# Four value jobs and two query cuts move from the cross-attention stage into the folding stage

**Profile.** How to read it: one execution, slowest core, us unless ns; L and a number is a source line. 1 busy time by engine, 2 the same in 40 slices (tenths; PEclk the granted TensorE clock), 3 DMA queues, 4 the chain that set the end, 5 groups by cost and what they waited for, 6 DMA issues and landing times. The chain is left out here.

```text
span 822.5 us, 12183 instructions
## 1 busy us (share of the span) xinstructions
PE 755.3 (92%) x4329; PEld 393.8 (48%) x4329; DVE 620.3 (75%) x1107; ACT 427.4 (52%) x879; POOL 149.9 (18%) x170
## 2 busy tenths in 40 slices
PE   8874887999999999999999998899868999999997
PEld 5431232333223333222333231287547888888886
DVE  4899687888998899999898760067614778778786
ACT  1552463676667776657777867822123333333353
POOL 2564000000000000000000000013141455555520
PEclk9986797999999999999999998999999999999999
DMA  7796321120000000000440000030001222222103
GB/s 209 207 266 202 87 76 39 33 59 27 1 2 2 1 2 2 1 2 0 158 142 1 2 0 2 3 110 1 0 1 41 80 81 80 80 80 80 40 1 103
DMA packets 27152, 47.32 MB, mean 58 GB/s; under 512 B 6112, under 2 KB 23008, under 8 KB 26336
## 3 DMA queue, kind: packets, MB, share of 16 engines
q1 hardware_dynamic: 25184, 43.94, 17.8%
q10 hardware_dynamic: 1920, 2.75, 1.2%
HBM read 38.16 MB, written 8.39 MB: 57 GB/s over the span
## 5 line engine op out<-in xcount | busy, mean ns | idle before, releaser
L486 DVE TENSOR_REDUCE part_max<-psum 128x1 f32<-128x512 f32 (+3 forms) x560 | 341.4, 669 | 55.0 <-PE psum L672 50.0
L591 ACT ACTIVATE probs<-psum 128x512 f32<-128x512 f32 (+3 forms) x640 | 293.7, 539 | 155.5 <-PE psum L697 154.5
L672 PE MATMUL psum<-k_stack,q_stack 96*128 96x512 bf16 (+4 forms) x640 | 214.9, 364 | 18.6 <-DVE psum L472 11.2
L697 PE MATMUL psum<-q_stack,k_stack 98*128 98x512 bf16 (+4 forms) x640 | 202.3, 357 | 13.1 <-DMA q_stack<-shift 11.3
L709 PE MATMUL psum<-probs,v_all 128*17 128x512 f32 (+3 forms) x1280 | 149.7, 540 | 0.3
L672 PEld LDWEIGHTS psum<-k_stack,q_stack 96*128 96x128 bf16 (+1 forms) x640 | 60.1, 99 | 171.9 <-DVE part_max L486 121.5
L697 PEld LDWEIGHTS psum<-q_stack,k_stack 98*128 98x128 bf16 (+1 forms) x640 | 60.9, 99 | 94.3 <-ACT probs L591 39.2
L1471 PE MATMUL psum<-ctx_part,qc_part 128*128 128x512 f32 (+1 forms) x384 | 84.7, 371 | 5.0 <-POOL qc_part L1253 4.1
L877 POOL MEMSET eps<- 128x4 f32 x1 | 0.1, 102 | 459.6 <-POOLq L273 459.6
L1545 PE MATMUL psum<-v_parts,p_part 128*128 128x512 f32 (+3 forms) x416 | 76.9, 341 | 0.0
L1471 PEld LDWEIGHTS psum<-ctx_part,qc_part 128*128 128x128 f32 x384 | 67.3, 192 | 18.9 <-issue 4.9
(11 more groups left out here) (140 smaller groups left out, 681.6 us busy)
## 6 DMA issues: line engine op xcount, KB each, us to landing
mask<-in_mask SPq DMA_DIRECT2D x16, 800.5 KB, 4.4
pieces<-k_stack SPq DMA_DIRECT2D x24, 256.0 KB, 5.0
q_stack<-pieces SPq DMA_DIRECT2D x24, 256.0 KB, 4.2
k_stack<-pieces SPq DMA_DIRECT2D x24, 256.0 KB, 4.7
x_sb<-in_x SPq DMA_DIRECT2D x4, 512.0 KB, 8.9
out<-x_sb SPq DMA_DIRECT2D x8, 256.0 KB, 2.2
q_stack<-in_ctxT SPq DMA_DIRECT2D x1, 1601.0 KB, 11.1
probs<-in_cos ACTq DMA_DIRECT2D x4, 256.0 KB
```

The lines of the kernel that those rows point to most:

```text
L486: nc.vector.tensor_reduce(part_max[:, h:h + m, r, c:c + 1], src, axis=AX_X, op=ALU.max).then_inc(m_read, 1)
L591: nc.scalar.activation(probs[:, s % 2, h, col:BLK], s_bank[h][:, col:BLK], ACT.Exp, scale=ATTN_SCALE).then_inc(exp_done, 1)
L672: last = nc.tensor.matmul(out, q_stack[b][0:rows, g * G + h, r * P:(r + 1) * P], k_stack[c][0:rows, g * G + h, 0:keys], start=True, stop=True)
L697: nc.tensor.matmul(s_bank[h][:, col:BLK], k_stack[s // TPB][0:rows, g * G + h, (s % TPB) * P:(s % TPB + 1) * P], q_stack[b][0:rows, g * G ...
```

**Timings so far.**

| what | us |
|---|---|
| median of 3 runs (lowest, highest) | 825.88 (825.82, 826.51) |
| the profiled execution: its own time, and its span | 824.24, 822.5 |
| self-attention stage, by the timeline | 0 to 532.4 |
| folding stage | 533.1 to 604.9 |
| cross stage | 605.2 to the end |
| TensorE busy over the span | 755.3 (92%) |
| TensorE's granted clock, mean; at 580:585; at 605:610; at 610:615 | 0.961; 0.66; 0.87; 0.79 |
| one tile's scores in the loop, by the chain of waits | 2.81 (12 instructions) and 1.98 or 1.99 (12) |
| first tile: scores taken 614.51, maximum ready 618.57, exponential's sum read | 620.34 |
| loop, from one tile to the next | 10.8 |

**Task.**

```python
def _L0_xattn_ref(q, k, v, mask, Wq, bq, Wk, bk, Wv, bv, Wo, bo):
    Q = q @ Wq.T + bq
    K = k @ Wk.T + bk
    V = v @ Wv.T + bv
    d_k = Q.shape[-1]
    e = jnp.einsum('bsd,btd->bst', Q, K) / jnp.sqrt(jnp.float32(d_k))
    MASK_FILL = jnp.float32(-2 ** 15)
    e = jnp.where(mask == 0, MASK_FILL, e)
    a = jax.nn.softmax(e, axis=-1)
    y = jnp.einsum('bst,btd->bsd', a, V)
    return y @ Wo.T + bo
...
x = x + _L0_xattn_ref(_layernorm(x, axis=-1), ctx_1024, ctx_1024, mask_BxSxS2_ik1, ...)
```

**Change tried.** Value jobs 0 to 3 of the seven are computed in the folding stage, placed in `ORDER` between the queries, each in a PSUM bank of its own (those of `a_bank` and `y_bank`, which are free by then). ScalarE and VectorE cut them there. The query pieces of the first two tiles are cut in the folding stage too: the high piece behind query 0's copy on ScalarE, the low one at the end of GpSimd's program. "sum" and "norm" 3 stand elsewhere in the list. In the cross stage jobs 4 to 6 are left, in banks 6, 7 and 5, with no wait between them, and the wait for all values' low pieces moves from ahead of the loop to ahead of the first tile's transposes. `qc_parts` and five semaphores are created a level further out.

```diff
@@ fold
-             ("output", 3), ("norm", 2), ("job", 5), ("job", 6), ("query", 0), ("query", 1), ("sum", 0),
-             ("query", 2), ("norm", 3), ("query", 3)]
+             ("output", 3), ("norm", 2), ("job", 5), ("job", 6), ("query", 0), ("sum", 0), ("value", 0),
+             ("norm", 3), ("value", 1), ("query", 1), ("value", 2), ("query", 2), ("value", 3), ("query", 3)]
...
+            for h in range(2):
+                pool.wait_ge(qc_high, h + 1)
+                nc.gpsimd.tensor_tensor(qc_parts[1][:, h, :, :], x2_t[:, :, 0, h * P:(h + 1) * P],
+                                        qc_parts[0][:, h, :, :].bitcast(F32), ALU.subtract).then_inc(qc_low, 1)
...
+            for n in range(V_EARLY):
+                j = V_JOBS[n][0]
+                dve.wait_ge(v_high, n + 1)
+                nc.vector.tensor_tensor(v_parts[:, j:j + 2, 1, :], v_bank[n].rearrange("p (m e) -> p m e", m=2),
+                                        v_parts[:, j:j + 2, 0, :].bitcast(F32), ALU.subtract).then_inc(v_low, 1)
...
+                if tb == 0:
+                    act.wait_ge(n_copied, in_n.index(("query", 0)) * EC + EC)
+                    for h in range(2):
+                        nc.scalar.activation(qc_parts[0][:, h, :, :], x2_t[:, :, 0, h * P:(h + 1) * P],
+                                             ACT.Copy).then_inc(qc_high, 1)
+
+            def value(n):
+                j = V_JOBS[n][0]
+                act.wait_ge(v_ready, n + 1)
+                nc.scalar.activation(v_parts[:, j:j + 2, 0, :], v_bank[n].rearrange("p (m e) -> p m e", m=2),
+                                     ACT.Copy).then_inc(v_high, 1)
...
+            def value(n):
+                pe.wait_ge(w_copied, 4)
+                pe.wait_ge(a_copied, NB * EC)
+                pe.wait_ge(x_added, NB * 2)
+                for m, j in enumerate(V_JOBS[n]):
+                    for k in range(EC):
+                        last = nc.tensor.matmul(v_bank[n][:, m * E:(m + 1) * E], ctx_t[:, k, j * P:(j + 1) * P],
+                                                keep["w_vo"][:, k, :], start=k == 0, stop=k == EC - 1)
+                last.then_inc(v_ready, 1)
@@ cross
-    v_bank = [banks(psum, 6), banks(psum, 7)]
+    v_bank = {4: banks(psum, 6), 5: banks(psum, 7), 6: banks(psum, 5)}
...
-            for h in range(2):
-                lower_query(h, h)
...
-            for h in range(2):
-                src = queries[:, :, 0, h * P:(h + 1) * P]
-                nc.scalar.activation(qc_parts[0][:, h, :, :], src, ACT.Copy).then_inc(qc_high, 1)
-            for n, tiles in enumerate(V_JOBS):
+            for n in range(V_EARLY, len(V_JOBS)):
...
-                if n == 1:
-                    exponential(0, 0)
+            exponential(0, 0)
...
                 pe.wait_ge(exp_done, i + 1)
+                if isinstance(i, int) and i == 0:
+                    pe.wait_ge(v_low, len(V_JOBS))
...
-            for n, tiles in enumerate(V_JOBS):
-
-                if n >= 2:
-                    pe.wait_ge(v_low, n - 1)
-                for m, j in enumerate(tiles):
+            for n in range(V_EARLY, len(V_JOBS)):
+                for m, j in enumerate(V_JOBS[n]):
...
-            pe.wait_ge(v_low, len(V_JOBS))
             pairs(pe, body)
```

More of the change, by code:

```diff
@@ L57, with keys_of @@
 X_SCALE = float(DH) ** -0.5
+V_JOBS = [range(j, min(j + 2, S2_TILES)) for j in range(0, S2_TILES, 2)]
+V_EARLY = 4
+def keys_of(j):
+    return P if j < S2_TILES - 1 else S2_TAIL
 X_FILL = -(2.0 ** 15) / X_SCALE
@@ L794, in fold @@
     x2_t, row_fill, w_tern = keep["x2_t"], keep["row_fill"], keep["w_tern"]
+    v_parts, v_ready, v_high, v_low = keep["v_parts"], keep["v_ready"], keep["v_high"], keep["v_low"]
+    qc_parts, qc_high, qc_low = keep["qc_parts"], keep["qc_high"], keep["qc_low"]
     front = front_views(keep["q_stack"])
@@ L821, in fold @@
     w_bank = [banks(psum, 6), banks(psum, 7)]
+    v_bank = a_bank + y_bank
     sum_at = w_bank[1][:, E:E + 1]
@@ L999, in query @@
                                          bias=bias_c[:, c:c + 1]).then_inc(n_copied, 1)
+                if tb == 0:
[8 more added lines that the diff above has]
+                                     ACT.Copy).then_inc(v_high, 1)
             for c in range(EC):
                 nc.scalar.activation(ctx_parts[0][:, c, 0:S2], ctx_t[:, c, :], ACT.Copy).then_inc(ctx_high, 1)
-            steps = {"turn": turn_attn, "norm": turn_norm, "query": query,
+            steps = {"turn": turn_attn, "norm": turn_norm, "query": query, "value": value,
                      "job": lambda n: take(n) if n >= 2 else None,
@@ L1087, in total @@
                 nc.tensor.matmul(sum_at, ones[:, :], abs_sum[:, :], start=True, stop=True).then_inc(abs_everywhere, 1)
-            steps = {"turn": turn, "output": output, "norm": normed, "query": query, "job": job, "sum": total}
+            def value(n):
[7 more added lines that the diff above has]
+                last.then_inc(v_ready, 1)
+            steps = {"turn": turn, "output": output, "norm": normed, "query": query, "job": job, "sum": total,
+                     "value": value}
             for what, n in ORDER:
@@ L1112, in cross @@
     zeros = sb("zeros_s2", [P, S2])
-    qc_parts = [sb(f"qc_part{n}", [P, 2, EC, P], F32R) for n in range(2)]
+    qc_parts, qc_high, qc_low = keep["qc_parts"], keep["qc_high"], keep["qc_low"]
     e = sb("e", [P, 2, S2])
@@ L1139, in cross @@
     y_bank = banks(psum, 6)
-    v_bank = [banks(psum, 6), banks(psum, 7)]
-    V_JOBS = [range(j, min(j + 2, S2_TILES)) for j in range(0, S2_TILES, 2)]
+    v_bank = {4: banks(psum, 6), 5: banks(psum, 7), 6: banks(psum, 5)}
     x_bank = [[banks(psum, n) for n in pair] for pair in ((0, 1), (2, 3), (4, 5), (6, 7))]
@@ L1149, in cross @@
     set_done = sem("set_done3")
[L1150 to L1154, removed]
+    v_ready, v_high, v_low = keep["v_ready"], keep["v_high"], keep["v_low"]
     filled = sem("filled")
@@ L1192, in cross @@
     PAIRS = TILES // 2
-    def keys_of(j):
-        return P if j < S2_TILES - 1 else S2_TAIL
     def pairs(engine, body):
@@ L1378, in _ @@
             take(0, 0)
-            for n, tiles in enumerate(V_JOBS):
+            for n in range(V_EARLY, len(V_JOBS)):
+                tiles = V_JOBS[n]
                 rows, m = keys_of(tiles[-1]), len(tiles)
@@ L1382, in _ @@
                 nc.vector.tensor_tensor(v_parts[0:rows, tiles[0]:tiles[0] + m, 1, :],
-                                        v_bank[n % 2][0:rows, 0:m * E].rearrange("p (m e) -> p m e", m=m),
+                                        v_bank[n][0:rows, 0:m * E].rearrange("p (m e) -> p m e", m=m),
                                         v_parts[0:rows, tiles[0]:tiles[0] + m, 0, :].bitcast(F32),
@@ L1550, in _ @@
             score(0, 0, 1)
-            for n, tiles in enumerate(V_JOBS):
-                if n >= 2:
-                    pe.wait_ge(v_low, n - 1)
-                for m, j in enumerate(tiles):
+            for n in range(V_EARLY, len(V_JOBS)):
+                for m, j in enumerate(V_JOBS[n]):
                     for k in range(EC):
-                        last = nc.tensor.matmul(v_bank[n % 2][0:keys_of(j), m * E:(m + 1) * E],
+                        last = nc.tensor.matmul(v_bank[n][0:keys_of(j), m * E:(m + 1) * E],
                                                 ctx_t[:, k, j * P:j * P + keys_of(j)], w_vo[:, k, :],
@@ L1624, in build @@
             keep["beta"] = sbo("beta", [P, 1])
+            keep["qc_parts"] = [sbo(f"qc_part{n}", [P, 2, EC, P], F32R) for n in range(2)]
+            for name in ("qc_high", "qc_low", "v_ready", "v_high", "v_low"):
+                keep[name] = own.enter_context(nc.semaphore(name))
             keep["abs_max"] = sbo("abs_max", [P, TILES])
```

**Predicted.** TensorE was taken to bound the stretch: of 11.2 us idle some 1.8 stays at the edge, and 1.0 us of clock returns, summed as 10.5 us. Forecast 815.4 us, range 813.6 to 817.6 us.

**Effect.** Faster: a run takes 1.3% less time than it did.

The changed kernel took 813.84 us (median of 4 runs, 812.08 to 815.49) against 825.85 us (4 runs, 825.41 to 826.51). The ratio is 0.9868, with a 95% interval of 0.985 to 0.9886; by it the gain is 10.9 us (9.4 to 12.4). The quotient of the two medians is 0.9855, by which the gain is 12.0 us. In 18 later runs the kernel before had a median of 824.65 us, 10.8 above the changed kernel; one of these 18 ran in a slow state, at a mean granted clock of 0.554, and took 1232.39 us. The execution of the changed kernel that was profiled took 815.49 us, span 813.6 us, and is the slowest of its four.

What follows compares the result with a forecast made beforehand.

Steps and rivals of the forecast that it cites:

- every pause filled is gained in full: From the second query to the loop's end: TensorE works or waits, so the gain is the idle removed plus returning clock.
- 4.79 us of pauses between the queries: Folding stage: TensorE waits 1.36, 1.24, 1.45 and 0.74 us for ScalarE to empty one bank pair; value jobs fill these.
- 2.3 us at the edge of the stages: Between folding and cross stage: TensorE's idle of 4.06 us shrinks to some 1.8, as the query's cut goes.
- 1.44 and 0.92 us of waits in the cross stage: Start of cross stage: TensorE's idle before values whose banks or low pieces aren't ready, counted as going.
- the last query's start 2.1 to 2.4 us later: Folding stage: four value jobs, about 7 us, fill 4.79 us of pauses and push the last query to about 606.0.
- some 1.8 us of idle to stay at the edge: End of folding stage: the last query's copy must still end before the stage does, keeping some 1.8 us idle.
- 1.0 us of a possible 1.8: First scores, 6.58 us against 4.8 in the loop: with less idle before them the clock dip may shrink or vanish.
- exponential and low pieces would not hold the first transposes: Before the loop's first transposes: both ready about 6.4 us behind the scores, in time; transposes come 9.5 us sooner.
- strongest way to the other side: TensorE without pauses gets half the clock longer; 24 us of it costs 12 us, ending at 827.4; slower by over 0.2%: 0.03.
- forecast of 10.5 us: Whole change: summed gain from idle removed and clock regained, kept by the loop behind, which TensorE alone paces.

**Why the prediction was right.**

The main cause of the gain is that pauses of TensorE went away in a stretch that it paces: by starts of instructions, about 8.0 us in the folding stage and at the edge of the stages, and 2.95 us in front of the values and the second tile's scores; another 1.57 us came back because the first scores of the cross stage ran at full clock. Together 12.5 us, against 12.45 us measured over the stretch from the folding stage's first instruction to the loop's first transposes. The moved value work itself is neutral: four jobs of 1.73 us are 6.9 us longer in one stage and 6.9 us shorter in the next.

- The prediction said that TensorE bounds the stretch and that every pause filled is gained in full. Right over this stretch. With the value jobs placed behind the queries rather than between them, the same work in the same stage, the pauses between the queries came back and the stretch was shortened by 5.3 us only (6.5 at the same clock, by estimate).
- It counted 4.79 us of pauses between the queries and 2.3 us at the edge of the stages, 7.05 together. Measured: from query 0 to the first scores 26.50 us before and 25.44 us after, with 6.9 us of value work more in it, so 8.0 us of pause. Too small by 0.9 us. The step that was mis-sized is reading a pause from the brackets: they count from the modelled end of the last product, which lies up to 0.27 us behind the moment when the next could have started (a query's row is 3.70 us long before a pause, but an unbroken one starts its successor 3.43 us on). Counted by starts, the pauses between the queries were 5.6 us.
- It counted 1.44 and 0.92 us of waits in the cross stage, 2.36. Measured 9.87 us less there, of which 6.9 is the work that moved: 2.95, too small for the same reason. With only the banks and the wait changed, nothing moved, the stretch was 2.92 us shorter.
- It put the last query's start 2.1 to 2.4 us later in its stage, since 7 us of work fill 4.79 us. It came 1.34 us later, from 66.80 to 68.14 us behind the start of the folding stage: 7.0 us of work less 5.6 of pause, the same error from the other side.
- It expected some 1.8 us of idle to stay at the edge, because the last query's copy ends the stage. Measured 1.76 us, of which the copy takes 1.27 (from 606.94 on ScalarE). Moving only the query cut gave the same 1.76 us.
- For the clock it counted 1.0 us of a possible 1.8, not knowing whether the fall would vanish. It vanished: 6.41 us became 4.84 from the first scores' start to the first value job. The fall goes with the longer pause: with the values early but the query cut at the edge, 4.05 us of pause, the first scores took 6.47 us; with the query cut early alone, 1.76 us of pause, 5.00 us. The Trainium skill, "TensorE: Matmul & The Clock Gate", Part 1, says that idleness halves this clock and activity gives it back; the two runs agree. The fall over query 0 is another case: the granted clock was 0.50 there with no idle time before it.
- It expected that exponential and low pieces would not hold the first transposes. Right: no pause stands ahead of them in any of the profiles with the later wait. But the margin is small: the first tile's exponential ended at 620.09 us and the transposes began at 620.70, so by estimate no more than another 0.6 us of TensorE's work between the first scores and these transposes could have been moved away with a gain.
- Its strongest way to the other side was that TensorE, without pauses, is granted half the clock for a longer stretch. That did not come in the part that the pauses left: query 0 took 5.21 us as before, and the granted clock was 1.00 from 590 us to the end of the loop (590:775). Behind the loop it was 0.83 at 795:805, 1.00 before, which cost 1.5 us; whether the change has a part in that is open.
- The forecast of 10.5 us was 2 us short over the stretch (12.45): 1.5 us in the pauses, 0.6 in the clock. The kernel's time doesn't measure that finely: its gain is 12.0 us by the medians and 10.9 by the ratio, 9.4 to 12.4. So the mechanism was right, and the size came with some luck: both errors have the same sign, 813.84 us lies only 0.24 above the lower end of the range (813.6 to 817.6), and the stretch's 12.45 us taken off the 825.88 us before would have given 813.4, just outside.

**What to carry to other kernels.**

Where one engine paces a stretch and waits in it for short copies, independent work of that engine from a later stage can fill the waits. Here the moved work cost nothing over the stretch and each filled wait was gained in full, but only with the work between the waits: with the work behind them these waits stayed (5.3 of 12.45 us). Size such waits by the distance of starts, against the distance in an unbroken row, not by the printed idle time. And look first for waits that need no move: two more banks and a wait placed at the first true reader gave 2.9 of the 12.5 us here.

**What the hardware showed beside this.**

The clock at the first scores followed the length of the pause in all six profiles: behind 4.05 or 4.06 us (three kernels) 24 instructions took 6.47 to 6.58 us, behind 1.76 to 1.83 us (three kernels) 5.00 or 5.01 us.

In every profile the granted clock was 0.50 (1.2 GHz) for 2 us or more of query 0, which took 5.21 us or more by starts against 3.43 for the others, though TensorE wasn't idle before it: it had issued 32 instructions with a single column each for some 3.4 us. Neither kernel avoids those 1.8 us.

Stages with the same code took different times in the six profiles, one of each kernel. The folding stage began 532.27 to 536.65 us into the span. The part behind the first transposes took 191.31 to 191.43 us in four of them and 192.86 and 192.90 us in the other two, where 24 products of the last stage took 4.57 and 4.64 us in place of about 3.1. These two are the kernels with value jobs between the queries, and with one profile each it is open whether the placing or the launch decides it; further profiles of the same kernels would show it. The kernel before alone took 823.24 to 826.45 us in 17 launches. So a difference of one or two microseconds between two spans says little by itself: the stretch that differs in code shows what an edit did there, and only several runs of each kernel show what is left of it at the end.
